# Layer-norm factors of a decoder layer: the inverse root taken as a power on GpSimd instead of a root on ScalarE and a reciprocal on VectorE

## The chip, the core and the metric

One core of one Trainium2 chip runs one launch that computes a whole decoder layer. The metric is device time in microseconds. The engines are named as the profile names them: PE (TensorE), with PEld for its weight loads, DVE (VectorE), ACT (ScalarE), POOL (GpSimd) and SP (SyncE, which issues the DMAs here).

## The reference

Sixteen sequences of 256 tokens with 256 channels go through three blocks with a residual each; each block's input is layer-normalised. The first block (an RWKV time mix and channel mix) has two more norms inside. So five sets of norm factors are needed, each over all 4096 tokens.

```
def _layernorm(x, axis=-1, eps=1e-05):
    m = jnp.mean(x, axis=axis, keepdims=True)
    v = jnp.var(x, axis=axis, keepdims=True)
    return (x - m) / jnp.sqrt(v + eps)
...
    x = x + _L0_attn_ref(_layernorm(x, axis=-1), ...)       # inside: layernorm -> time mix (wkv scan), layernorm -> channel mix
    x = x + _L0_xattn_ref(ctx_1024, _layernorm(x, axis=-1), mask, ...)   # 16 heads, 120 context rows
    x = x + _L0_ffn_ref(_layernorm(x, axis=-1), ...)         # 8-bit weights, 16-bit activations, gelu, 1024 hidden units
```

In the feed-forward block the activations are scaled by the largest magnitude of the whole normalised tensor, and later by that of the whole hidden tensor: two maxima over all partitions.

## The kernel before

The 4096 tokens are 32 tiles of 128 partitions, kept in SBUF (`xs`). The kernel is a row of passes, each a block with one instruction list per engine; all engines meet at the end of each block. Within a block engines wait for each other by semaphores, and each engine works strictly in the order of its list. The passes are: `prepare_pass` (context keys and values, first statistics, and the factors of the first two norms, which follow from each other), `time_mix_pass`, `channel_mix_pass`, `project_pass` (queries; weights of the feed-forward block rounded to whole numbers), `attention_pass`, `hidden_pass` and `output_pass`.

The row statistics of all 32 tiles are ready when a pass begins, so the factors come from a short serial chain on [128, 32] tiles in a buffer `small`. On DVE, `variance` does six steps, of which the last (L136) writes `vpe`, the variance plus epsilon. `root` on ACT takes the square root of it (L118). DVE then takes the reciprocal (L147, or L339 and L347 in `prepare_pass`), sharpens the result by one Newton step (`refine`, L123 to L126), and makes the shift (L149). Each DVE step waits for the one before it by the semaphore `linked`; ACT adds to `rooted`. `prepare_pass` does this twice in a row (the second norm's variance comes from the first's factors), `channel_mix_pass`, `project_pass` and `hidden_pass` once each at their start. What uses the factors comes next: ACT normalises tiles (L456, L730, L1030), or DVE does (L1508).

Other work at those places:
- `prepare_pass`: POOL makes the identity matrix `ident` (L250, L252), for which PE's first transposes wait.
- `channel_mix_pass`: DVE splits the weights `c_wk` (L784, L786) once their DMA has landed; POOL takes differences of neighbouring tokens (`c_diff`, L707) of the first normalised group; DVE mixes with them (L799).
- `project_pass`: POOL fills five pairs of packed buffers (`k_pack` L997, `q_pack` L999) and some constants, then scales and rounds two weight matrices (L1015, L1018), each after DVE has computed their scales (L1066 to L1070). DVE makes the third part of the queries (L1089); SP stores it (L963) and then loads packed rows (L912 and on).
- `hidden_pass`: POOL's list begins with a maximum over all partitions (`largest_of_all`, L1418), whose input `h_one` DVE makes from the factors (L1492 to L1494), and whose output DVE waits for (L1497).

ACT's tables (sets of functions) are loaded as the order of its functions needs them; the compiler places these loads.

Of the kernel before, what the change touches and what calls it, by code (L numbers as in the profile page):

```python
# [12 lines left out]
ALU = mybir.AluOpType  # L13
ACT = mybir.ActivationFunctionType
# [6 lines left out]
P = 128  # L21
# [5 lines left out]
NT = N // P  # L27
# [84 lines left out]
STEPS = 12  # L112


def root(act, out, in_, chain, at):

    act.wait_ge(chain.linked, at)
    act.activation(out, in_, ACT.Sqrt).then_inc(chain.rooted, 1)  # L118


def refine(chain, dve, rstd, t, v):
# [19 lines left out]

def norm_factors(chain, dve, stats, small):

    msum, var, vpe, t, std, rstd, shift = (small[:, i, :] for i in range(7))
    variance(chain, dve, stats, msum, var, vpe, t)
    chain.wait_root()
    chain.link(dve.reciprocal(rstd, std))  # L147
    refine(chain, dve, rstd, t, vpe)
    chain.link(dve.scalar_tensor_tensor(shift, msum, -0.5, rstd, ALU.mult, ALU.mult))  # L149
    return rstd, shift  # L150


NORM_LINKS = VARIANCE_LINKS + 1 + REFINE_LINKS + 1

# [13 lines left out]
def prepare_pass(nc, shared, dram):  # L168


    with ExitStack() as stack:
# [19 lines left out]
        x_in = [m.sem(f"s_x_in{n}") for n in range(LOADS)]  # L191
        ctx_in = [m.sem(f"s_ctx_in{n}") for n in range(STORES)]
        FIRST_ROOT = VARIANCE_LINKS
        SECOND_ROOT = FIRST_ROOT + 1 + REFINE_LINKS + 1 + 3

        def chunks(bank):
            return bank[:, 0:CC * GB * S2].rearrange("p (c s) -> p c s", c=CC)
# [7 lines left out]
        with nc.Block() as block:  # L205
# [41 lines left out]

            @block.gpsimd
            def _(pool):
                pool.memset(ident[:], 0.0).then_inc(s["ident"], 1)  # L250
                pool.wait_ge(s["ident"], 1)
                pool.affine_select(out=ident[:], in_=ident[:], compare_op=ALU.not_equal, fill=1.0, base=0,  # L252
                                   pattern=[[-1, P]], channel_multiplier=1).then_inc(s["ident"], 1)
                pool.memset(decay_row[:], 0.0).then_inc(s["rows"], 1)
                pool.wait_ge(s["decay"], 1)
                pool.wait_ge(s["rows"], 1)
                for c in range(CC):
                    two = slice(c * GB, (c + 1) * GB)
                    pool.tensor_scalar(decay_row[:, two, :], decay_row[:, two, :], decay[:, c:c + 1], None, ALU.add).then_inc(s["rows"], 1)
                pool.wait_ge(s["rows"], 1 + CC)  # L260
                pool.memset(decay_row[:, :, 0:1], NEG_HUGE).then_inc(s["rows_set"], 1)

            @block.scalar
            def _(act):
                act.wait_ge(s["par_in"], 16)
                act.activation(rise[:], par[:, DECAY, :], ACT.Exp).then_inc(s["exp_decay"], 1)

                def high_parts(product):
                    if product == 0:
                        act.wait_ge(s["w_raw_in"], 16 * PRODUCED)  # L270
                        act.wait_ge(s["others"], 1)
                    for c in range(CC):
                        for parts, factor in ((w_now, par[:, TMK + product, c:c + 1]), (w_before, others[:, product, c:c + 1])):
                            act.activation(parts[0][:, product, c, :], w_raw[:, product, c, :], ACT.Copy, scale=factor).then_inc(s["w_hi"], 1)

# [12 lines left out]

                for g in range(G):
                    step(g, g % 2)  # L290
                    if g >= G - PRODUCED - 1 and g < G - 1:
                        high_parts(g - (G - PRODUCED - 1))
                root(act, std, vpe, chain, start + FIRST_ROOT)
                root(act, std_y, vpe_y, chain, start + SECOND_ROOT)

            @block.vector
            def _(dve):
# [38 lines left out]
                dve.wait_ge(s["stats"], NT)  # L336
                variance(chain, dve, stats, msum, var, vpe, t)
                chain.wait_root()
                chain.link(dve.reciprocal(rstd, std))  # L339
                refine(chain, dve, rstd, t, vpe)  # L340
                chain.link(dve.scalar_tensor_tensor(shift, msum, -0.5, rstd, ALU.mult, ALU.mult))

# [1 line left out]
                chain.link(dve.tensor_tensor(var_y, var_y, var, ALU.mult))  # L344
                chain.link(dve.tensor_scalar(vpe_y, var_y, EPS, None, ALU.add))
                chain.wait_root()
                chain.link(dve.reciprocal(rstd_y, std_y))  # L347
                refine(chain, dve, rstd_y, t, vpe_y)
                chain.link(dve.tensor_tensor(shift_y, shift, rstd_y, ALU.mult))
                chain.link(dve.tensor_tensor(rstd_y, rstd, rstd_y, ALU.mult))  # L350
# [2 lines left out]
            def _(pe):  # L353
# [23 lines left out]
                                             start=(k == 0), stop=(k == CC - 1))  # L377
                    last.then_inc(s["v"], 1)

                pe.wait_ge(s["ident"], 2)  # L380
                transposes(0, 0)
                pe.wait_ge(s["w_in"], 2 * 16)
                for g in range(G):
# [266 lines left out]
def channel_mix_pass(nc, shared, dram):  # L650

    with ExitStack() as stack:
# [38 lines left out]
        with nc.Block() as block:  # L691
# [6 lines left out]

            @block.gpsimd
            def _(pool):  # L700
                pool.memset(xn[:, :, :, 0:1], 0.0).then_inc(s["zeros"], 1)

                def difference(g):
# [15 lines left out]

            @block.scalar  # L720
            def _(act):
                root(act, small[:, 4, :], small[:, 2, :], chain, start + VARIANCE_LINKS)
                act.wait_ge(chain.linked, start + NORM_LINKS)

                def normalise(g):
# [197 lines left out]
    return bass.AP(flat.tensor, flat.offset, [list(flat.ap[0]), [4 * HD, H // 2], [3 * HD, 2], [1, HD]])  # L923


def project_pass(nc, shared, dram):


    with ExitStack() as stack:
# [23 lines left out]
        with nc.Block() as block:  # L953
# [37 lines left out]

            @block.gpsimd
            def _(pool):

                for i in range(SLOTTED):

# [22 lines left out]

            @block.scalar  # L1020
            def _(act):
                root(act, small[:, 4, :], small[:, 2, :], chain, start + VARIANCE_LINKS)
                act.wait_ge(chain.linked, start + NORM_LINKS)

                def normalise(g):
# [395 lines left out]
def hidden_pass(nc, shared, dram):  # L1421

    with ExitStack() as stack:
# [19 lines left out]
        with nc.Block() as block:  # L1443
            @block.sync
            def _(sp):
                sp.dma_start(b_in[:], dram["b_in"]).then_inc(s["b_in"], 16)
                sp.dma_start(bias[:], dram["b_out"].to_broadcast([P, C])).then_inc(s["bias"], 16)

            @block.gpsimd
            def _(pool):  # L1450
                largest_of_all(pool, one_largest[:], s["column"], all_largest[:], s["everywhere"])
# [12 lines left out]
            def _(act):  # L1464
                root(act, small[:, 4, :], small[:, 2, :], chain, start + VARIANCE_LINKS)
                act.wait_ge(s["b_in"], 16)
                act.wait_ge(s["ready"], 1)

# [224 lines left out]
def build(nc, dram):  # L1693
# [5 lines left out]
    with ExitStack() as stack:  # L1699
        m = Memory(nc, stack)  # L1700
        shared = {
            "whole": stack,
            "chain": Chain(m.sem("linked"), m.sem("rooted")),
            "xs": m.sb("xs", [P, NT, C]),
            "ident": m.sb("ident", [P, P]),
            "stats": m.sb("stats", [P, NT, 6]),
# [83 lines left out]
```

## Time and profile before

| | |
|---|---|
| median of 3 runs | 974.39 us (972.2 to 980.12) |
| profiled execution: its own time | 976.13 us |
| profiled execution: span | 974.3 us |
| busy in the span | PE 787.0, PEld 600.7, DVE 694.0, ACT 551.3, POOL 128.5 us |
| mean granted TensorE clock | 0.916 of full speed |

The median is that of other executions than the profiled one; its span is the time between first and last instruction on the core. Busy shares are means over passes with different limits, so they do not say what a step at the start of a pass costs; for that one reads the rows around it in order of time.

### The profile page before, as it was taken

How to read it: one execution, taken by the hardware profiler on the slowest of the kernel's cores; microseconds unless marked ns; L12 is line 12 of the kernel's file. 1: busy time of each engine (PE TensorE's matmuls, PEld its weight loads, DVE VectorE, ACT ScalarE, POOL GpSimd, SP SyncE). 2: the span in 40 equal slices, each digit the busy share in tenths (PEclk: the TensorE clock that was granted, in tenths of full speed). 3: DMA queues.
4: the chain of work that ended last, by engine and by line, in shares of the span. 5: the costliest groups of instructions: out<-in, count | busy, mean ns of one | idle time of the engine just before them, and what ended most of it. 6: DMA issues, size and time to landing. Idle time of an engine off the chain costs nothing. (4 is left out here: it accounts for less than half of the span.)

```text
span 974.3 us, 14880 instructions
## 1 busy us (share of the span) xinstructions
PE 787.0 (81%) x5200; PEld 600.7 (62%) x5200; DVE 694.0 (71%) x1112; ACT 551.3 (57%) x867; POOL 128.5 (13%) x100
## 2 busy tenths in 40 slices
PE   4745999999739999999995673499988984985898
PEld 3634888888528778888884331266666642442897
DVE  1372899989686768676754872677888846995797
ACT  1445999986545555445543452155555553775994
POOL 1000000000022201222205950000000002330000
PEclk9976999999869999999997787599999996997899
DMA  9520000000020000000005399859999500000012
GB/s 249 171 72 31 0 1 1 1 1 1 0 97 2 1 0 0 0 0 0 0 1 145 99 139 167 139 52 109 118 118 107 46 2 6 1 0 1 22 65 87
DMA packets 79689, 49.89 MB, mean 51 GB/s; under 512 B 30379, under 2 KB 79019, under 8 KB 79275
## 3 DMA queue, kind: packets, MB, share of 16 engines
q1 hardware_dynamic: 79635, 49.19, 32.3%
q8 instruction: 32, 0.52, 0.3%
q14 instruction: 22, 0.18, 0.1%
HBM read 33.37 MB, written 15.40 MB: 50 GB/s over the span
## 5 line engine op out<-in xcount | busy, mean ns | idle before, releaser
L865 PE MATMUL c_ps_h<-c_xk,c_wk 128*128 128x512 f32 x384 | 97.7, 404 | 19.0 <-DVE c_xk L804 9.6
L1255 DVE TENSOR_REDUCE a_top<-a_ps_s 128x4 f32<-128x480 f32 x128 | 78.5, 651 | 28.4 <-PE a_ps_s L1337 27.0
L865 PEld LDWEIGHTS c_ps_h<-c_xk,c_wk 128*128 128x128 f32 x384 | 69.8, 191 | 44.6 <-DVE c_square L830 20.5
L1236 ACT ACTIVATE a_probs<-a_ps_p 120x512 f32<-120x512 f32 x128 | 70.1, 590 | 42.7 <-PE a_ps_p L1351 42.5
L873 PE MATMUL c_ps_o<-c_wv,c_squares 128*128 128x256 f32 x768 | 94.2, 284 | 0.0
L873 PEld LDWEIGHTS c_ps_o<-c_wv,c_squares 128*128 128x128 f32 x768 | 92.7, 192 | 0.1
L1337 PE MATMUL a_ps_s<-k_pack,q_pack 97*128 97x120 bf16 x512 | 52.7, 232 | 33.0 <-PEq L953 19.2
L1683 PE MATMUL o_ps<-w_out,o_hi 128*128 128x256 f32 x256 | 62.9, 287 | 16.3 <-DVE o_lo L1651 16.2
L757 ACT ACTIVATE c_square<-c_ps_h 128x512 f32<-128x512 f32 x64 | 38.3, 598 | 60.9 <-PE c_ps_h L865 58.1
L1337 PEld LDWEIGHTS a_ps_s<-k_pack,q_pack 97*128 97x128 bf16 x512 | 35.9, 104 | 55.7 <-issue 30.5
L1683 PE MATMUL o_ps<-w_out,o_lo 128*128 128x256 f32 x256 | 61.8, 283 | 0.0
L1683 PEld LDWEIGHTS o_ps<-w_out,o_hi 128*128 128x128 f32 x256 | 49.0, 191 | 18.4 <-DVE o_lo L1651 18.4
L1478 ACT ACTIVATE hidden<-h_ps_h,h_b_in,h_back 128x512 f32 (+1 forms) x64 | 48.4, 784 | 17.8 <-PE h_ps_h L1559 15.7
L830 DVE TENSOR_TENSOR c_square<-c_square,c_ps_h 128x512 f32<-128x512 f32 x64 | 43.3, 685 | 17.4 <-ACT c_square L757 15.2
L1559 PE MATMUL h_ps_h<-h_hi,w_in 128*128 128x512 bf16 x128 | 50.8, 397 | 4.3 <-DVE h_lo L1517 4.3
L1351 PE MATMUL a_ps_p<-q_pack,k_pack 100*120 100x256 bf16 x256 | 50.3, 282 | 4.0 <-DMA q_pack<-a_top_t 1.9
L1559 PE MATMUL h_ps_h<-h_lo,w_in 128*128 128x512 bf16 x128 | 50.6, 395 | 0.0
L1683 PEld LDWEIGHTS o_ps<-w_out,o_lo 128*128 128x128 f32 x256 | 49.0, 192 | 0.0
L1651 DVE SCALAR_TENSOR_TENSOR o_lo<-hidden,out_back,o_hi 128x512 fp32r<-128x512 f32 (+1 forms) x64 | 43.9, 747 | 7.1 <-ACT o_hi L1623 7.1
L1530 DVE TENSOR_REDUCE h_largest<-hidden 128x1 f32<-128x512 f32 (+1 forms) x64 | 41.4, 680 | 10.2 <-ACT hidden L1478 9.9
L834 DVE TENSOR_TENSOR c_squares<-c_square,c_squares 128x512 fp32r<-128x512 f32 x64 | 43.9, 686 | 1.9 <-ACT c_squares L762 1.0
L762 ACT ACTIVATE c_squares<-c_square 128x512 fp32r<-128x512 f32 x64 | 40.0, 625 | 5.3 <-DVE c_square L830 5.3
(261 smaller groups left out, 1806.9 us busy)
## 6 DMA issues: line engine op xcount, KB each, us to landing
q_pack<-q_parts SPq DMA_DIRECT2D x96, 128.0 KB, 6.4
q_parts<-p_q_parts SPq DMA_DIRECT2D x24, 256.0 KB, 6.8
k_pack<-k_parts SPq DMA_DIRECT2D x96, 60.0 KB, 6.6
xs<-in_x SPq DMA_DIRECT2D x4, 1024.0 KB, 12.9
out<-xs SPq DMA_DIRECT2D x16, 256.0 KB, 2.2
k_parts<-s_k_parts SPq DMA_DIRECT2D x6, 480.0 KB, 7.3
s_ctx<-in_ctx SPq DMA_DIRECT2D x2, 960.0 KB, 9.9
context_values<-s_values SPq DMA_DIRECT2D x2, 960.0 KB, 6.2
```

Source lines behind the costliest of these rows:

```text
L830: dve.tensor_tensor(square[:, k % 4, :], square[:, k % 4, :], ps_h[k % 2][:], ALU.mult).then_inc(s["square"], 1)
L834: dve.tensor_tensor(squares[1][:, k - 1, :], square[:, (k - 1) % 4, :], squares[0][:, k - 1, :].bitcast(F32), ALU.subtract).then_inc(s["lo ...
L865: last = pe.matmul(ps_h[h % 2][:], w_k[w_part][:, k, h * P:(h + 1) * P], k_parts[x_part][:, k, :], start=(n == 0 and k == 0), stop=(n == l ...
L873: last = pe.matmul(banks[j // 2][:, (j % 2) * C:(j % 2 + 1) * C], acts[:, k, j * P:(j + 1) * P], weight[:, k, :], start=(n == 0 and k == 0 ...
L1236: act.activation(probs[:, p, :], ps_p[p % 2][0:S2, :], ACT.Exp, scale=HD ** -0.5).then_inc(s["probs"], 1)
L1255: dve.tensor_reduce(top[:, tile, quad * 4:quad * 4 + 4], ps_s[n % 2][:, 0:4 * S2].rearrange("p (h s) -> p h s", h=4), AX.X, ALU.max, negat ...
L1337: last = pe.matmul(ps_s[n % 2][:, j * S2:(j + 1) * S2], q_pack[i][0:Q_ROWS, h, tile * P:(tile + 1) * P], k_pack[i][0:Q_ROWS, h, :], start= ...
L1351: last = pe.matmul(ps_p[p % 2][0:S2, j * T:(j + 1) * T], k_pack[i][0:ALL_ROWS, h, :], q_pack[i][0:ALL_ROWS, h, :], start=True, stop=True)
L1478: act.activation(hidden[:, h, bass.ds(g * GN, GN)], ps_h[h % 4][:], ACT.Gelu, bias=b_in[:, h:h + 1], scale=back[:, h:h + 1]).then_inc(s["g ...
L1559: last = pe.matmul(ps_h[h % 4][:], w_in[:, k, h * P:(h + 1) * P], part[:, k, :], start=(k == 0 and n == 0), stop=(k == CC - 1 and n == 1))
L1651: dve.scalar_tensor_tensor(lo[:, h, :], levels(g, h, h + 1).rearrange("p o t -> p (o t)"), out_back[:, h:h + 1], hi[:, h, :].bitcast(F32), ...
L1683: last = pe.matmul(ps_o[i][t // 2][:, t % 2, :], piece[:, h, t * P:(t + 1) * P], w_out[:, h, :], start=(h == 0 and n == 0 and t % 2 == 0), ...
```

## The change

The root and the reciprocal become one instruction on POOL: `vpe` raised to the power -0.5, by a two-input operation whose second input is a constant tile `minus_half` (filled once at the start). DVE's Newton step stays. In POOL's lists the power stands first in `channel_mix_pass`, `project_pass` and `hidden_pass`, and last in `prepare_pass`. In `project_pass` POOL also waits until the power is done before it fills its buffers. The semaphore for `ident` counts one more.

```
-def root(act, out, in_, chain, at):
-
-    act.wait_ge(chain.linked, at)
-    act.activation(out, in_, ACT.Sqrt).then_inc(chain.rooted, 1)
+def inverse_root(pool, out, in_, minus_half, chain, at):
+
+    pool.wait_ge(chain.linked, at)
+    pool.tensor_tensor(out, in_, minus_half, ALU.pow).then_inc(chain.rooted, 1)
...
     chain.wait_root()
-    chain.link(dve.reciprocal(rstd, std))
     refine(chain, dve, rstd, t, vpe)
...
             @block.gpsimd
             def _(pool):
+                pool.memset(shared["minus_half"][:], -0.5).then_inc(s["ident"], 1)
                 pool.memset(ident[:], 0.0).then_inc(s["ident"], 1)
-                pool.wait_ge(s["ident"], 1)
+                pool.wait_ge(s["ident"], 2)
...
+                inverse_root(pool, rstd, vpe, shared["minus_half"][:], chain, start + FIRST_ROOT)
+                inverse_root(pool, rstd_y, vpe_y, shared["minus_half"][:], chain, start + SECOND_ROOT)
...
             @block.gpsimd
             def _(pool):
+                inverse_root(pool, small[:, 5, :], small[:, 2, :], shared["minus_half"][:], chain, start + VARIANCE_LINKS)
+                pool.wait_ge(chain.rooted, ROOTS_OF_PREPARE + 2)
 
                 for i in range(SLOTTED):
...
             @block.gpsimd
             def _(pool):
+                inverse_root(pool, small[:, 5, :], small[:, 2, :], shared["minus_half"][:], chain, start + VARIANCE_LINKS)
                 largest_of_all(pool, one_largest[:], s["column"], all_largest[:], s["everywhere"])
...
             @block.scalar
             def _(act):
-                root(act, small[:, 4, :], small[:, 2, :], chain, start + VARIANCE_LINKS)
                 act.wait_ge(s["b_in"], 16)
```

On ACT the four loads of the root's table go, and two loads that brought back the table in use before: ahead of the first exponential of `time_mix_pass` (L483) and of the first tanh of `channel_mix_pass` (L767).

POOL's list at the start of `hidden_pass`, before (the first L1418 is a load of POOL code, the second the maximum over partitions; L1459 likewise a load of code and the addition of a bias):

```order
L1184 UNCONDITIONAL_BRANCH
L1449 UNCONDITIONAL_BRANCH [waits barrier_Pool_Activation_PE_DVE_SP_gather]
L1418 ISA
L1418 ISA h_all<-h_one 128x1 [waits h_column]
L1459 ISA
L1459 TENSOR_TENSOR xs<-xs,h_bias 128x1024 [waits h_xhat,h_everywhere,h_bias]
```

and now:

```order
L1186 UNCONDITIONAL_BRANCH
L1451 UNCONDITIONAL_BRANCH [waits barrier_Pool_Activation_PE_DVE_SP_gather]
L118 TENSOR_TENSOR h_small<-h_small,minus_half 128x32 [waits linked]
L1420 ISA
L1420 ISA h_all<-h_one 128x1 [waits h_column]
L1462 ISA
L1462 TENSOR_TENSOR xs<-xs,h_bias 128x1024 [waits h_xhat,h_everywhere,h_bias]
```

The power stands ahead of the code load, and waits for DVE; no code load stands ahead of the power.

POOL's list where `channel_mix_pass` ends and `project_pass` begins, before:

```order
L712 TENSOR_TENSOR xs<-xs,x1s 128x512 x2
L691 UNCONDITIONAL_BRANCH
L992 UNCONDITIONAL_BRANCH [waits barrier_Pool_Activation_PE_DVE_SP_gather]
L997 MEMSET k_pack 4x1920
L999 MEMSET q_pack 1x4096 [waits p_ones]
```

and now:

```order
L711 TENSOR_TENSOR xs<-xs,x1s 128x512 x2
L689 UNCONDITIONAL_BRANCH
L993 UNCONDITIONAL_BRANCH [waits barrier_Pool_Activation_PE_DVE_SP_gather]
L118 TENSOR_TENSOR p_small<-p_small,minus_half 128x32 [waits linked]
L1000 MEMSET k_pack 4x1920 [waits rooted]
L1002 MEMSET q_pack 1x4096 [waits p_ones]
```

The fills, and all that POOL does after them in this pass, now stand behind DVE's variance and the power.

## Rows read from the trace of the kernel before

**Rows 1.** Instructions in time, end of the prepare pass (start us, us, engine, line).

```profile
72.33 0.18 DVE L136 TENSOR_SCALAR small<-small 128x32 f32<-128x32 f32 x1
72.54 0.23 ACT L118 ACTIVATE small<-small 128x32 f32<-128x32 f32 x1 [4.91 <-DVE small L136]
73.26 0.19 DVE L123 TENSOR_TENSOR small<-small 128x32 f32<-128x32 f32 x1
...
79.11 0.48 PE L591 MATMUL t_ps_t<-ident,t_yhat 128*128 128x128 f32 x1 [13.90 <-ACT t_yhat L460]
```

**Rows 2.** The line of the root (L118): durations, and what ended its engine's idle time.

```profile
L118 ACT ACT_TABLE_LOAD  x4: 1283/1283/1283, 66.4 to 805.2; - x4
...
  DVE c_small L136: 0.2, 1
```

**Rows 3.** Time mix by stretch: length, busy of PE, PEld, DVE, ACT, POOL; TensorE clock.

```profile
95.00:117.00 22.00, 22.00 (x104) 17.98 (x103) 18.86 (x14) 20.82 (x27) 0.00 (x0) 1.00 0.00 1
```

**Rows 4.** Instructions in time, time mix and channel mix, ACT's table loads.

```profile
99.90 1.28 ACT L483 ACT_TABLE_LOAD   x1
...
302.84 1.28 ACT L767 ACT_TABLE_LOAD   x1
...
304.89 7.32 PE L873 MATMUL c_ps_o<-c_wv,c_squares 128*128 128x256 f32 x59
```

**Rows 5.** POOL's groups by line and shape: count, busy us, mean ns.

```profile
L707 POOL TENSOR_TENSOR c_diff<-c_xn 128x512 f32<-128x512 f32 x16 | 17.9, 1138 | 169.3 <-ACT c_xn L737 169.3
...
L1018 POOL TENSOR_SCALAR w_out<-p_raw 128x2048 fp32r<-128x2048 f32 x1 | 7.4, 7406 | 0.1
```

**Rows 6.** Instructions in time at the very start, POOL.

```profile
12.27 0.28 POOL L252 TENSOR_SCALAR_AFFINE_SELECT ident<-ident 128x128 f32<-128x128 f32 x1 [11.34 <-issue]
```

**Rows 7.** Instructions in time, start of the channel mix.

```profile
273.57 0.19 DVE L149 SCALAR_TENSOR_TENSOR c_small<-c_small 128x32 f32<-128x32 f32 x1
...
275.52 1.23 DVE L784 CAST c_wk<-c_square 128x2048 fp32r<-128x2048 f32 x1 [1.75 <-DMA c_square<-in_fWk]
...
277.39 2.58 POOL L707 TENSOR_TENSOR c_diff<-c_xn 128x512 f32<-128x512 f32 x1 [6.78 <-ACT c_xn L737]
```

**Rows 8.** Instructions in time, start of the project pass.

```profile
522.15 1.69 POOL L997 MEMSET k_pack<- 4x1920 bf16 x1 [37.09 <-POOLq L691]
...
523.39 0.49 DVE L136 TENSOR_SCALAR p_small<-p_small 128x32 f32<-128x32 f32 x1
...
525.09 2.35 DVE L125 TENSOR_SCALAR p_small<-p_small 128x32 f32<-128x32 f32 x1
```

**Rows 9.** Instructions in time, project pass, rounding of the weights (SPq: SP's DMA issues).

```profile
562.93 3.60 POOL L1015 TENSOR_TENSOR p_raw<-p_raw,p_scale 128x2048 f32<-128x2048 f32 x1 [1.09 <-DVE p_scale L1070]
...
564.79 7.19 DVE L1089 TENSOR_TENSOR p_q_parts<-p_q_rest,p_q_parts 128x512 bf16<-128x512 f32 x2 [0.15 <-ACT p_q_parts L1051]
...
566.62 7.41 POOL L1018 TENSOR_SCALAR w_out<-p_raw 128x2048 fp32r<-128x2048 f32 x1
566.81 5.55 SPq L963 DMA_DIRECT2D q_parts<-p_q_parts  x3
572.41 0.47 SPq L912 DMA_DIRECT2D q_pack<-q_parts  x1
```

**Rows 10.** Instructions in time, start of the hidden pass.

```profile
806.47 0.18 DVE L136 TENSOR_SCALAR h_small<-h_small 128x32 f32<-128x32 f32 x1
...
809.43 0.22 DVE L1494 TENSOR_REDUCE h_one<-h_ends 128x1 f32<-128x64 f32 x1
811.47 0.38 POOL L1418 PARTITION_ALL_REDUCE h_all<-h_one  x1 [29.32 <-issue]
811.88 0.15 DVE L1497 TENSOR_SCALAR h_all<-h_all 128x1 f32<-128x1 f32 x1 [2.23 <-POOL h_all L1418]
```

**Rows 11.** Instructions in time, start of the output pass.

```profile
892.14 0.22 DVE L1637 TENSOR_REDUCE o_one<-h_largest 128x1 f32<-128x64 f32 x1 [0.31 <-PEq L1443]
898.10 0.38 POOL L1418 PARTITION_ALL_REDUCE o_all<-o_one  x1 [22.80 <-issue]
```

More of the change, by code:

```diff
@@ L112, with inverse_root @@
 STEPS = 12
-def root(act, out, in_, chain, at):
-    act.wait_ge(chain.linked, at)
-    act.activation(out, in_, ACT.Sqrt).then_inc(chain.rooted, 1)
+def inverse_root(pool, out, in_, minus_half, chain, at):
+    pool.wait_ge(chain.linked, at)
+    pool.tensor_tensor(out, in_, minus_half, ALU.pow).then_inc(chain.rooted, 1)
 def refine(chain, dve, rstd, t, v):
@@ L142, in norm_factors @@
 def norm_factors(chain, dve, stats, small):
-    msum, var, vpe, t, std, rstd, shift = (small[:, i, :] for i in range(7))
+    msum, var, vpe, t, _, rstd, shift = (small[:, i, :] for i in range(7))
     variance(chain, dve, stats, msum, var, vpe, t)
     chain.wait_root()
-    chain.link(dve.reciprocal(rstd, std))
     refine(chain, dve, rstd, t, vpe)
@@ L150, in norm_factors @@
     return rstd, shift
-NORM_LINKS = VARIANCE_LINKS + 1 + REFINE_LINKS + 1
+NORM_LINKS = VARIANCE_LINKS + REFINE_LINKS + 1
 PRODUCED = 3
@@ L193, in prepare_pass @@
         FIRST_ROOT = VARIANCE_LINKS
-        SECOND_ROOT = FIRST_ROOT + 1 + REFINE_LINKS + 1 + 3
+        SECOND_ROOT = FIRST_ROOT + REFINE_LINKS + 1 + 3
         def chunks(bank):
@@ L249, in _ @@
             def _(pool):
+                pool.memset(shared["minus_half"][:], -0.5).then_inc(s["ident"], 1)
                 pool.memset(ident[:], 0.0).then_inc(s["ident"], 1)
-                pool.wait_ge(s["ident"], 1)
+                pool.wait_ge(s["ident"], 2)
                 pool.affine_select(out=ident[:], in_=ident[:], compare_op=ALU.not_equal, fill=1.0, base=0,
@@ L261, in _ @@
                 pool.memset(decay_row[:, :, 0:1], NEG_HUGE).then_inc(s["rows_set"], 1)
+                inverse_root(pool, rstd, vpe, shared["minus_half"][:], chain, start + FIRST_ROOT)
+                inverse_root(pool, rstd_y, vpe_y, shared["minus_half"][:], chain, start + SECOND_ROOT)
             @block.scalar
@@ L292, in _ @@
                         high_parts(g - (G - PRODUCED - 1))
-                root(act, std, vpe, chain, start + FIRST_ROOT)
-                root(act, std_y, vpe_y, chain, start + SECOND_ROOT)
             @block.vector
@@ L338, in _ @@
                 chain.wait_root()
-                chain.link(dve.reciprocal(rstd, std))
                 refine(chain, dve, rstd, t, vpe)
@@ L346, in _ @@
                 chain.wait_root()
-                chain.link(dve.reciprocal(rstd_y, std_y))
                 refine(chain, dve, rstd_y, t, vpe_y)
@@ L378, in projections @@
                     last.then_inc(s["v"], 1)
-                pe.wait_ge(s["ident"], 2)
+                pe.wait_ge(s["ident"], 3)
                 transposes(0, 0)
@@ L700, in _ @@
             def _(pool):
+                inverse_root(pool, small[:, 5, :], small[:, 2, :], shared["minus_half"][:], chain, start + VARIANCE_LINKS)
                 pool.memset(xn[:, :, :, 0:1], 0.0).then_inc(s["zeros"], 1)
@@ L721, in _ @@
             def _(act):
-                root(act, small[:, 4, :], small[:, 2, :], chain, start + VARIANCE_LINKS)
                 act.wait_ge(chain.linked, start + NORM_LINKS)
@@ L923, in diagonal @@
     return bass.AP(flat.tensor, flat.offset, [list(flat.ap[0]), [4 * HD, H // 2], [3 * HD, 2], [1, HD]])
+ROOTS_OF_PREPARE = 2
 def project_pass(nc, shared, dram):
@@ L993, in _ @@
             def _(pool):
+                inverse_root(pool, small[:, 5, :], small[:, 2, :], shared["minus_half"][:], chain, start + VARIANCE_LINKS)
+                pool.wait_ge(chain.rooted, ROOTS_OF_PREPARE + 2)
                 for i in range(SLOTTED):
@@ L1021, in _ @@
             def _(act):
-                root(act, small[:, 4, :], small[:, 2, :], chain, start + VARIANCE_LINKS)
                 act.wait_ge(chain.linked, start + NORM_LINKS)
@@ L1450, in _ @@
             def _(pool):
+                inverse_root(pool, small[:, 5, :], small[:, 2, :], shared["minus_half"][:], chain, start + VARIANCE_LINKS)
                 largest_of_all(pool, one_largest[:], s["column"], all_largest[:], s["everywhere"])
@@ L1464, in _ @@
             def _(act):
-                root(act, small[:, 4, :], small[:, 2, :], chain, start + VARIANCE_LINKS)
                 act.wait_ge(s["b_in"], 16)
@@ L1703, in build @@
             "chain": Chain(m.sem("linked"), m.sem("rooted")),
+            "minus_half": m.sb("minus_half", [P, NT]),
             "xs": m.sb("xs", [P, NT, C]),
```

## The prediction

> **What bounds the kernel now.** The view by stretches comes first, since it says where a microsecond on ACT or DVE counts. In the time mix PE is busy 22.00 of 22.00 us at the full granted clock [rows 3]: there PE is the bound, and nothing that ACT saves moves the end. The norm factors lie between the passes, and there the rows in order of time show something else: a serial chain with every other engine waiting. Before the time mix PE has idled 13.90 us when its first transpose starts, and what released it is the normalising of ACT that needs the factors [rows 1]. The same holds at the start of the project pass [rows 8] and of the hidden pass, where even a maximum on POOL and DVE's steps behind it hang on the factors [rows 10]. So what is to be weighed is the chain at five places (two in the prepare pass, three at starts of passes), and what POOL does around each of them. The 551 us of ACT as a whole tell nothing here.
>
> **What is removed.** One link of the chain is the stretch from the end of the step that makes `vpe` to the start of the Newton step: 72.33 + 0.18 = 72.51 to 73.26, so 0.75 us [rows 1]. In it are 0.03 us to ACT, a root of 0.23, the way back, and the reciprocal. That is all the change can save per norm by its instructions: 5 x 0.75 = 3.75 us if the new one cost nothing.
>
> Six table loads of 1.28 us go too. Four stood ahead of the root, but what ended ACT's wait there was DVE's L136, 0.2 us later than the load in the channel mix [rows 2], so they lay under DVE's variance steps: nothing to gain. One stood ahead of the first exponential of the time mix, while PE had 22 us of work without a gap; one ahead of the first tanh of the channel mix, with 59 matmuls (7.32 us) starting as ACT comes to that tanh [rows 3, 4]. I put all six at nothing; PE's own work hides the last two.
>
> **What the power costs (D).** No row shows a power on POOL. From below: a plain two-input operation. `c_diff` takes 1.14 us for 512 columns and L1015 3.60 for 2048 [rows 5, 9], so 1.6 ns a column and 0.3 us besides; 32 columns make 0.37 us. From above: POOL works in software steps, and L1018 shows what two simple operations on a column cost there: 7.41 us / 2048 = 3.6 ns, so 1.8 ns each [rows 5]. A power is a logarithm, a product and an exponential. I count it at forty such operations: 32 x 40 x 1.8 ns = 2.3, with 0.3 about **2.6 us**; a hundred give 6.1 us. It is an estimate; 0.37 and 6.1 are the ends I keep. I stay nearer to L1018 than to `c_diff`, because a power can't be one operation. Handing over costs 0.03 us each way as far as rows show it (DVE to ACT [rows 1], POOL's maximum to DVE [rows 10]); I take 0.1 for both. A link is then D + 0.1 instead of 0.75, so D - 0.65 longer: **+1.95 us**.
>
> The Trainium skill (GPSIMD Engine Reference, section Performance pitfalls for Q7 kernels) gives 4 cycles for each step of a dependent chain in fp32. Forty dependent steps on 32 columns at the 1.2 GHz of its specifications would, as an estimate from that page, be 4.3 us, with 0.3 about 4.6; no row here shows such a chain, and by that rule the sum below would be 22 us instead of 12. It is the long rival's side.
>
> **Start.** PE's first transposes wait for `ident`, finished at 12.55 after a long wait for POOL's code [rows 6]. One small fill stands ahead of it now: +0.1 us.
>
> **Prepare pass.** Two links on the path to PE's first transpose of the time mix: 2 x 1.95 = **+3.9 us**, or -0.4 at D = 0.37 (with the 0.1 for hand-over a link is then 0.18 shorter). Nothing covers it; the PE clock has no say, as PE stands still before and after the change.
>
> **Channel mix.** The factors end at 273.76. DVE then waits 1.75 us for the weights' DMA anyway, so the split L784 starts late only if the link grows by more than that: +0.2. The other branch goes over ACT, PE and ACT to POOL's `c_diff`; its first piece took 2.58 us against a mean of 1.14 [rows 5, 7], so it was held 1.44 us. A delay up to that is free; 1.95 costs **+0.5 us**. If the cover were gone the full 1.95 would count.
>
> **Project pass.** Here POOL matters more than DVE. In the trace POOL begins its fills at 522.15, at the pass's start, and collides with DVE: L136 takes 0.49 us instead of 0.18, and L125 2.35 instead of about 0.18 [rows 8, 1]. With POOL waiting for the power, L136 is free and L125 meets the first fill (1.69 us) at most, so DVE's chain itself gets back one or two microseconds. But POOL's list now starts behind the power: L136 ends at 523.57, with D and hand-over 526.27, against 522.15: everything POOL does in this pass is 4.1 us later. Queued behind it are ten fills, the constants, and both scalings and roundings. Does that reach the end? The second pair of L1089 on DVE, two instructions over 512 columns, takes 7.19 us and ends at 571.98, in the middle of POOL's L1018 (566.62 to 574.03); SP's stores sit 5.55 us over them and the loads of packed rows start at 572.41, right behind [rows 9]. So POOL's rounding sets when SP goes on, and SP then issues row after row. POOL had one gap there, 1.09 us waiting for DVE's scale [rows 9], which may take up a part; but DVE's scales themselves wait for POOL's fills, so I count little of it: **+3.8 us** (3.0 to 4.1).
>
> **Hidden pass.** The maximum over partitions began at 811.47 though its input was done at 809.65: it waited 1.8 us for nothing that DVE does. In the output pass the same instruction comes 6.0 us after the pass's start (892.14 to 898.10) with an input done at 892.36 [rows 10, 11]. So a load of POOL's code of 6.0 us stands ahead of it, which now runs under DVE's variance and factors. With the power ahead of it in POOL's list it starts at 806.65 + 0.05 + 2.6 = 809.3, ends at 815.3, against 811.47: **+3.8 us**; 1.6 even at D = 0.37. DVE's own delay of 1.95 is under it.
>
> **Sum.** 0.1 + 3.9 + 0.5 + 3.8 + 3.8 = 12.1 us; in general 4 D + 1.2, and a further D - 2.1 above D = 2.1. From the profiled execution's 976.13 that is 988.2; that execution stands 1.7 above the median of the three runs, and from the median 974.39 it is **986.5 us**.
>
> **The rivals.**
> - *Short power* (D under 1.5; at 0.37). The links gain 0.18 us each, but POOL's late start in the project pass and the code load in the hidden pass remain: 4 x 0.37 + 1.2 = 2.7, so 977.1. For it: 128 x 32 is tiny and POOL's plain operations are short. Against: it needs a power as cheap as an addition.
> - *Long power* (D over 4): code for the power that is not pipelined, or that has to be fetched first. D = 6.1 gives 29.6 us, 1004.0. By the page's 4.6 us it is 22.1 us and 996.5.
> - *The collision in the project pass turns over* (on the not-slower side). L1089 is held because POOL's L1015, started 1.86 us ahead of it (562.93 against 564.79), and then L1018 come first. With POOL 4 us later and DVE's chain less held, L1089 may come first; it does if DVE gains more than 1.86 us on POOL there. SP then goes on up to 5.5 us earlier: 12.1 - 5.5 = 6.6, or 981.0. Against: DVE's scales hang on POOL's fills, so both shift together.
> - *The table loads were on the path* (faster). With the short power and all six loads at 1.28 us: 2.7 - 7.7 = -5.0, so 969.4. The Trainium skill (ScalarE: Activation LUTs, section What ACT_TABLE_LOAD costs) puts a switch at about 2.66 us with a drain; by that it would be 16 us off, an estimate, and 961.1. Against: DVE ended ACT's waits at the root [rows 2], and PE had no gap at the other two [rows 3, 4].
>
> **How the numbers follow.** Chances: the forecast (D from 1.5 to 4) 0.46, short power 0.24, long power 0.22, the collision 0.05, the loads 0.03. A difference of 1% is 9.7 us (about what a measurement of this kernel can tell from no change), which is D = 2.1. Slower by more: 0.30 of the forecast's 0.46 and the long power, 0.52. Within 1%: the forecast's other 0.16, the short power, the collision and half of the loads' case, 0.46. Faster by over 1%: 0.02. The range goes from the short power with 1 us for runs, 976, to D = 6.1, 1004; outside are the loads and about 0.12 of the long power.
>
> **What would show it.** Right: a power of 1.5 to 4 us on POOL; `h_all` beginning 6 us after the power's end; POOL's first fill of the project pass beginning after the power, and the whole rounding some 4 us later; the time mix as long as before. Wrong: a power under 0.6 us or over 6; a code load ahead of the power; L1089 starting ahead of L1015; a PE gap in the time mix that closes with its lost table load.

## The result, and the profile of the changed kernel

The change made the kernel slower: 1002.72 us (median of 4 runs, 999.35 to 1004.2) against 975.32 (median of 4 runs of the kernel before), a ratio of 1.0272 with a 95% interval of 1.022 to 1.0324. The profiled execution took 1001.52 us, its span is 999.7 against 974.3: 25.4 us more. POOL has gained what ACT lost and more; of the page's first part:

```profile
PE 786.0 (79%) x5200; PEld 600.7 (60%) x5200; DVE 692.0 (69%) x1107; ACT 542.6 (54%) x856; POOL 154.2 (15%) x106
```

POOL's busy time grew from 128.5 to 154.2 us, and the view of the power's line says by what (durations in ns: least, median, largest; then first and last start in us):

```profile
L118 POOL TENSOR_TENSOR small<-small,minus_half x2: 5432/5458/5484, 71.4 to 78.8; 128x32 f32<-128x32 f32 x2
L118 POOL TENSOR_TENSOR c_small<-c_small,minus_half x1: 5427/5427/5427, 279.9 to 279.9; 128x32 f32<-128x32 f32 x1
L118 POOL TENSOR_TENSOR p_small<-p_small,minus_half x1: 5439/5439/5439, 535.0 to 535.0; 128x32 f32<-128x32 f32 x1
L118 POOL TENSOR_TENSOR h_small<-h_small,minus_half x1: 5467/5467/5467, 825.3 to 825.3; 128x32 f32<-128x32 f32 x1
```

A power over 32 columns takes 5.43 to 5.48 us. That is D, and the forecast had 2.6.

Where the 25.4 us lie is read from the starts of the passes in the rows in order of time (the prepare pass ends with PE's first transpose, the output pass with the span):

| pass | before, us | after, us | difference | 4D + 1.2 + (D - 2.1), pass by pass, at D = 5.46 |
|---|---|---|---|---|
| prepare, to PE's first transpose | 79.11 | 87.73 | +8.62 | 0.1 + 9.6 |
| time mix | 191.39 | 190.70 | -0.69 | 0 |
| channel mix | 251.64 | 255.11 | +3.47 | 3.4 |
| project | 96.56 | 103.28 | +6.72 | 6.7 |
| attention | 186.54 | 187.00 | +0.46 | 0 |
| hidden | 86.90 | 93.48 | +6.58 | 6.7 |
| output | 82.16 | 82.40 | +0.24 | 0 |

**End of the prepare pass** (start us, us, engine, line), the answer to [rows 1]:

```profile
71.16 0.18 DVE L136 TENSOR_SCALAR small<-small 128x32 f32<-128x32 f32 x1
71.42 5.48 POOL L118 TENSOR_TENSOR small<-small,minus_half 128x32 f32<-128x32 f32 x1 [54.96 <-DVE small L136]
77.01 0.19 DVE L123 TENSOR_TENSOR small<-small 128x32 f32<-128x32 f32 x1 [5.67 <-POOL small L118]
...
87.73 0.47 PE L589 MATMUL t_ps_t<-ident,t_yhat 128*128 128x128 f32 x1 [23.69 <-ACT t_yhat L458]
```

The link from L136's end (71.34) to L123 is 5.67 us where it was 0.75: 0.08 to POOL, 5.48 of power, 0.11 back. Two such links make 2 x 4.92 = 9.8, and PE's gap grew from 13.90 to 23.69, so by 9.79. The table's 8.62 is less because DVE's chain began 1.17 us earlier in this execution (L136 at 71.16 against 72.33). In experiments 8 to 10, whose prepare pass is that of the kernel before, PE's first transpose starts at 75.00, 79.34 and 80.39, so such a shift is within the scatter.

**Start of the channel mix**, the answer to [rows 7]:

```profile
279.93 5.43 POOL L118 TENSOR_TENSOR c_small<-c_small,minus_half 128x32 f32<-128x32 f32 x1 [193.37 <-DVE c_small L136]
...
286.58 1.23 DVE L782 CAST c_wk<-c_square 128x2048 fp32r<-128x2048 f32 x1
...
290.15 2.04 POOL L706 TENSOR_TENSOR c_diff<-c_xn 128x512 f32<-128x512 f32 x2 [4.75 <-ACT c_xn L735]
```

DVE's split of the weights (L782) no longer waits for its DMA: the 1.75 us of cover are used up, and `c_diff` takes 1.02 us a piece instead of 2.58 for the first. Of a link 4.9 us longer, 3.47 reached the pass's end.

**Start of the project pass** and its rounding of the second matrix, the answers to [rows 8] and [rows 9] (the pass starts at 533.54):

```profile
535.04 5.44 POOL L118 TENSOR_TENSOR p_small<-p_small,minus_half 128x32 f32<-128x32 f32 x1 [38.60 <-DVE p_small L136]
540.54 1.69 POOL L1000 MEMSET k_pack<- 4x1920 bf16 x1
541.04 1.23 DVE L125 TENSOR_SCALAR p_small<-p_small 128x32 f32<-128x32 f32 x1
...
567.83 1.29 DVE L1091 TENSOR_TENSOR p_q_parts<-p_q_rest,p_q_parts 128x512 bf16<-128x512 f32 x2 [0.74 <-ACT p_q_parts L1053]
569.35 3.60 POOL L1018 TENSOR_TENSOR p_raw<-p_raw,p_scale 128x2048 f32<-128x2048 f32 x1
...
576.84 12.85 SPq L964 DMA_DIRECT2D q_parts<-p_q_parts  x3
580.25 3.60 POOL L1018 TENSOR_TENSOR p_raw<-p_raw,p_scale 128x2048 f32<-128x2048 f32 x1
580.97 8.34 DVE L1091 TENSOR_TENSOR p_q_parts<-p_q_rest,p_q_parts 128x512 bf16<-128x512 f32 x2 [0.80 <-ACT p_q_parts L1053]
583.95 7.41 POOL L1021 TENSOR_SCALAR w_out<-p_raw 128x2048 fp32r<-128x2048 f32 x1
589.73 0.47 SPq L910 DMA_DIRECT2D q_pack<-q_parts  x1
```

The fills begin 7.00 us after the pass's start instead of 0.01. Two pairs of DVE's L1091, one near each of POOL's two scalings, matter here; they are called the first and the second pair. Before, both came just behind a scaling and were held; the first one, and DVE's work on the second scale behind it, in the kernel before:

```profile
551.29 8.50 DVE L1089 TENSOR_TENSOR p_q_parts<-p_q_rest,p_q_parts 128x512 bf16<-128x512 f32 x2
559.72 2.27 DVE L1066 TENSOR_REDUCE p_largest<-p_raw 128x8 f32<-128x2048 f32 x1
```

Now the first pair slips in ahead of POOL's first scaling and takes 1.29 us; the second pair, 0.72 us behind the second scaling, is held as before and ends at 589.31. SP sits 12.85 us over the stores that wait for it, and goes on at 589.73: 56.19 after the pass's start, against 50.27 in [rows 9].

**Start of the hidden pass**, the answer to [rows 10]:

```profile
825.31 5.47 POOL L118 TENSOR_TENSOR h_small<-h_small,minus_half 128x32 f32<-128x32 f32 x1 [24.58 <-DVE h_small L136]
...
832.90 0.22 DVE L1496 TENSOR_REDUCE h_one<-h_ends 128x1 f32<-128x64 f32 x1
836.75 0.38 POOL L1420 PARTITION_ALL_REDUCE h_all<-h_one  x1 [5.97 <-issue]
837.16 0.15 DVE L1499 TENSOR_SCALAR h_all<-h_all 128x1 f32<-128x1 f32 x1 [4.04 <-POOL h_all L1420]
```

The power ends at 830.78, the maximum begins 5.97 us later though its input was done at 833.12, and DVE waits 4.04 us for it where it waited 2.23.

### The profile page after: what moved, and what is told of

The parts are those of the page before. It is cut to its first block and busy times, and to the rows that moved or that the text cites. A ratio compares the mean times of both kernels' runs of the same rounds, so it can differ in the third digit from the quotient of the medians.

```text
span 999.7 us, 14870 instructions
## 1 busy us (share of the span) xinstructions
PE 786.0 (79%) x5200; PEld 600.7 (60%) x5200; DVE 692.0 (69%) x1107; ACT 542.6 (54%) x856; POOL 154.2 (15%) x106
## 5 line engine op out<-in xcount | busy, mean ns | idle before, releaser
L1480 ACT ACTIVATE hidden<-h_ps_h,h_b_in,h_back 128x512 f32 (+1 forms) x64 | 48.4, 784 | 17.7 <-PE h_ps_h L1561 15.5
## 6 DMA issues: line engine op xcount, KB each, us to landing
xs<-in_x SPq DMA_DIRECT2D x4, 1024.0 KB, 12.1
```

The costliest lines, as they stand in the source:

```text
L1480: act.activation(hidden[:, h, bass.ds(g * GN, GN)], ps_h[h % 4][:], ACT.Gelu, bias=b_in[:, h:h + 1], scale=back[:, h:h + 1]).then_inc(s["g ...
```

## The experiments

The theory: the power's own 5.46 us makes the loss, at each place by the prediction's working. The rivals: the wait for POOL's list order (a loss that would stay with a shorter power), and the table loads or something they stood for.

**1 to 4. One place undone at a time.** In each kernel one pass has ACT's root and DVE's reciprocal back; the other powers stay. The edits, beside the old `root`, are in the prepare pass:

```
-                inverse_root(pool, rstd, vpe, ..., start + FIRST_ROOT)
-                inverse_root(pool, rstd_y, vpe_y, ..., start + SECOND_ROOT)
+                root(act, std, vpe, chain, start + FIRST_ROOT)
+                root(act, std_y, vpe_y, chain, start + SECOND_ROOT)
+                chain.link(dve.reciprocal(rstd, std))
+                chain.link(dve.reciprocal(rstd_y, std_y))
```

and in each of the three others (the `wait_ge` stands in the project pass alone; `True` brings the reciprocal back):

```
-                inverse_root(pool, small[:, 5, :], small[:, 2, :], ..., start + VARIANCE_LINKS)
-                pool.wait_ge(chain.rooted, ROOTS_OF_PREPARE + 2)
+                root(act, small[:, 4, :], small[:, 2, :], chain, start + VARIANCE_LINKS)
-                norm_factors(chain, dve, stats, small)
+                norm_factors(chain, dve, stats, small, True)
```

Expected of the prepare pass:

> The changed kernel with the two norms of the prepare pass taken back to ScalarE's root and VectorE's reciprocal. Theory (the power takes 5.46 us and each pass pays for it by its own chain): the prepare pass, up to the first transpose of the time mix, gets back 8.6 to 9.7 us and begins the time mix at about 79 us; the channel mix (255.1 us), project (103.3) and hidden pass (93.5) stay as long as in the changed kernel; in all 17.5 to 19 us slower than before. Rival (GpSimd's power disturbs other engines in general, by ports or the clock): less than 7 us come back, or the other passes change length by over 1 us.

Of the channel mix:

> The changed kernel with only the norm of the channel mix taken back. Theory (the link was covered for about 1.4 us by the wait for the weights and by the held difference on GpSimd, so the pass pays 3.4): the channel mix takes 251.6 us instead of 255.1, and the kernel is 24 us slower than before. Rival (no cover, each link pays 4.8 us): 250.3 us, and 22.6 us slower than before.

Of the project pass:

> The changed kernel with only the norm of the project pass taken back, and without GpSimd's wait for the power there. Theory (GpSimd's fills and roundings set the pass, and start 6.7 us later behind the power): the project pass takes 96.5 us instead of 103.3, and the kernel is 20.7 us slower than before. Rival (only the factors' chain pays, which gets 1 to 2.4 us back from the collisions with the fills): 2.4 to 3.8 us come back, 99.5 to 101 us, and about 24 us slower than before.

Of the hidden pass:

> The changed kernel with only the norm of the hidden pass taken back. Theory (the load of GpSimd's code for the maximum over partitions, 6.0 us, stood behind the power): the maximum begins 6.2 us after the pass's start instead of 12.9, the hidden pass takes 86.9 us instead of 93.5, and the kernel is 20.8 us slower than before. Rival (only the link pays, 4.8 us): 88.7 us, and 22.6 us slower than before.

Measured (ratios to the kernel before; the pass that was undone, and the same pass in the three others):

| undone | ratio | 95% | that pass, us | in the others | before |
|---|---|---|---|---|---|
| prepare (PE's gap) | 1.0173 | 1.0131 to 1.0216 | 13.89 | 23.68 | 13.90 |
| channel mix | 1.0239 | 1.0189 to 1.0288 | 251.49 | 254.96 to 255.06 | 251.64 |
| project | 1.021 | 1.0151 to 1.027 | 97.44 | 102.34 to 103.26 | 96.56 |
| hidden | 1.0189 | 1.0146 to 1.0232 | 85.99 | 92.88 to 94.21 | 86.90 |

PE's first transpose with the prepare pass undone, the one row that stands for them:

```profile
78.52 0.48 PE L599 MATMUL t_ps_t<-ident,t_yhat 128*128 128x128 f32 x1 [13.89 <-ACT t_yhat L468]
```

Each place gives back what it had cost, within 1 us: 9.8 us of PE's gap, 3.6, 5.8 and 7.5 us against the changed kernel. No other pass answers by more than its scatter; the widest is that of the attention pass, which has no power in any kernel and takes 185.54 to 188.89 us in these four. Against 1.0272 the four ratios gain 0.0099, 0.0033, 0.0062 and 0.0083, which add up to 0.0277. So the loss is the sum of four places that do not touch each other. Runs scatter by a few us, and of the four intervals only that of the prepare pass lies wholly below the changed kernel's, so the lengths of the passes say more than the ratios. In the project pass 0.9 us of the 6.7 were not given back; experiment 9 shows where these lie.

**5. Half of the power.** POOL raises only 16 of the 32 columns; the other half of the factors starts from 1.0 and is left to one Newton step, so its values are another computation's.

```
+    half = NT // 2
+    pool.memset(out[:, half:], 1.0).then_inc(chain.rooted, 1)
     pool.wait_ge(chain.linked, at)
-    pool.tensor_tensor(out, in_, minus_half, ALU.pow).then_inc(chain.rooted, 1)
+    pool.tensor_tensor(out[:, 0:half], in_[:, 0:half], minus_half[:, 0:half], ALU.pow).then_inc(chain.rooted, 1)
```

> The changed kernel with the power taken of only 16 of the 32 columns; the other 16 start from 1.0 (so half of the norm factors are left to one Newton step). Theory (the power costs by the column, 0.16 us each and 0.3 besides, and the passes pay as in the prediction's formula): a power takes 2.9 us, the hidden pass 91.0 us (before 86.9, changed 93.5), the project pass 100.7 (96.6, 103.3), the channel mix 252.4 (251.6, 255.1), and the kernel is 13.6 us slower than before instead of 27. Rival (a cost per instruction, such as code fetched at each call): a power of over 5 us still, pass lengths as in the changed kernel, 27 us slower.

Measured: a ratio of 1.0141 (1.01 to 1.0182), which is 13.7 us over the kernel before (9.7 to 17.7); the medians are 14.6 apart. The power of this kernel at the start of the hidden pass:

```profile
820.61 2.94 POOL L120 TENSOR_TENSOR h_small<-h_small,minus_half 128x16 f32<-128x16 f32 x1 [1.39 <-DVE h_small L138]
```

At 2.90 to 2.96 us of power PE's gap is 18.64, the channel mix 253.12, the project pass 100.63 and the hidden pass 91.21. The list order, the wait of the fills and the absence of ACT's loads are as in the changed kernel; besides D only a fill of 0.11 us ahead of each power differs, and about half of the loss is gone. The prediction's formula at D = 2.92 gives 4 x 2.92 + 1.2 + 0.8 = 13.7; that it meets the ratio to a tenth is luck, given the interval.

**6. The table loads put back.** ACT takes the five roots again, into a buffer that nobody reads, beside POOL's powers; one of the five stands for all:

```
+                act.wait_ge(chain.linked, start + VARIANCE_LINKS)
+                act.activation(small[:, 4, :], small[:, 2, :], ACT.Sqrt)
```

> The changed kernel with ScalarE's five roots put back beside the powers, results unused and nobody waiting for them, so that the four loads of the root's table and the two that bring the earlier table back return. Theory (all six loads lie under other work): all passes within 0.5 us of the changed kernel, 27 us slower than before. Rival (the loads were worth something): the time mix, counted from its first transpose to its end, 0.7 to 1.3 us longer than the changed kernel's 190.7, the channel mix 1.3 us longer than 255.1, up to 7.7 us in all.

Measured: 1.0264 (1.0222 to 1.0305), against 1.0272 without them. The time mix, which holds the load ahead of its first exponential (L485), is 190.61 us long against 190.70, the channel mix 254.94 against 255.11. The rows of three of the loads, in order of time:

```profile
107.85 1.28 ACT L485 ACT_TABLE_LOAD   x1
...
278.19 1.28 ACT L726 ACT_TABLE_LOAD   x1 [9.89 <-PEq L442]
...
313.85 1.28 ACT L771 ACT_TABLE_LOAD   x1
```

They are there, and cost nothing that shows: the intervals of the two ratios leave room for a few us, but no pass with a load put back is longer than in the changed kernel by more than 0.1 us (the project pass is 1.7 us shorter, at 101.61).

**7. The power by itself.** In the prepare pass, long before its factors, POOL runs powers over 1, 8, 16, 32 and 64 columns, a product over 32 columns, and a power on 16 partitions only, each after the one before; nothing reads them.

```
+                for n in (1, 8, 16, 32, 64):
+                    probe(pool.tensor_tensor(probe_out[:, 0:n], probe_in[:, 0:n], probe_exp[:, 0:n], ALU.pow))
+                probe(pool.tensor_tensor(probe_out[:, 0:32], ..., ALU.mult))
+                probe(pool.tensor_tensor(probe_out[0:16, 0:32], ..., ALU.pow))
```

> The changed kernel with eight more operations on GpSimd in the prepare pass, where it is idle: powers of 1, 8, 16, 32 and 64 columns on 128 partitions, a multiplication of 32 columns, and a power of 32 columns on 16 partitions. Theory (software that works through the columns one after the other, 16 partitions to a core): 0.4, 1.6, 2.9, 5.4 and 10.6 us, 0.37 us for the multiplication, and 5.4 us for 16 partitions. Rival (a fixed cost at each call): all powers near 5.4 us. Second rival (the cost goes by elements): 16 partitions take about 1 us.

POOL's groups by line and shape (count, busy us, mean ns):

```profile
L276 POOL TENSOR_TENSOR s_probe_out<-s_probe_in,s_probe_exp 128x64 f32<-128x64 f32 x1 | 10.5, 10549 | 0.1
L276 POOL TENSOR_TENSOR s_probe_out<-s_probe_in,s_probe_exp 128x32 f32<-128x32 f32 x1 | 5.4, 5425 | 0.1
L278 POOL TENSOR_TENSOR s_probe_out<-s_probe_in,s_probe_exp 16x32 f32<-16x32 f32 x1 | 5.4, 5417 | 0.1
...
L276 POOL TENSOR_TENSOR s_probe_out<-s_probe_in,s_probe_exp 128x16 f32<-128x16 f32 x1 | 2.9, 2900 | 0.1
...
L276 POOL TENSOR_TENSOR s_probe_out<-s_probe_in,s_probe_exp 128x8 f32<-128x8 f32 x1 | 1.7, 1657 | 0.1
...
L276 POOL TENSOR_TENSOR s_probe_out<-s_probe_in,s_probe_exp 128x1 f32<-128x1 f32 x1 | 0.6, 593 | 0.1
...
L277 POOL TENSOR_TENSOR s_probe_out<-s_probe_in,s_probe_exp 128x32 f32<-128x32 f32 x1 | 0.3, 252 | 0.1
```

From 1 to 64 columns (10.549 - 0.593) / 63 = 0.158 us a column and 0.43 besides; a product over the same 32 columns takes 0.25 us in all. The first of the powers, over one column, takes 0.59 us and starts 0.09 us behind the fill ahead of it, so no fetch of code shows for it, and 16 partitions cost what 128 do. The price goes with the columns and is not a fixed one; what POOL does in 158 ns on a column, no run here shows.

**8. POOL's code fetched early, without the change.** The kernel before, with a maximum over partitions that nobody reads at the end of POOL's lists of the attention and of the hidden pass. The attention's lines stand for both:

```
+                pool.wait_ge(warmed, 1)
+                wait(pool, s["v_block"], B - 1)
+                pool.partition_all_reduce(warm[1][:], warm[0][:], P, bass.bass_isa.ReduceOp.max).then_inc(warmed, 1)
```

> The kernel before, with an unused maximum over partitions at the end of GpSimd's list in the attention pass and in the hidden pass, so that the code for it is loaded while GpSimd is idle there. Theory (a load of 6.0 us stands ahead of each maximum): in the output pass the maximum begins 0.5 us after the pass's start instead of 6.0, which brings 5.5 us, and in the hidden pass it begins right after its input, 1.8 us earlier: 7.3 us faster than before. Rival (the wait is part of the maximum itself): no change.

Measured: 0.9943 (0.9915 to 0.997), 969.47 us against 974.93, so 5.5 us by the medians; the 7.3 expected lie inside the interval. Between the profiled executions the hidden pass is 1.76 us shorter and the output pass 5.15. The maxima in POOL's rows in order of time, the unused one in front:

```profile
784.25 0.38 POOL L1227 PARTITION_ALL_REDUCE a_warm<-a_warm  x1 [6.18 <-issue]
...
805.66 0.35 POOL L1424 PARTITION_ALL_REDUCE h_all<-h_one  x1 [21.03 <-DVE h_one L1503]
...
886.61 0.35 POOL L1424 PARTITION_ALL_REDUCE o_all<-o_one  x1 [10.65 <-DVE o_one L1646]
```

What ends POOL's wait is now DVE's input and no longer the issue: `h_all` begins 4.51 us after the pass's start (801.15) instead of 6.23, and `o_all` 0.32 us after `o_one` began (886.29) instead of 5.96 [rows 10, 11]. So an earlier call of the same function takes away the 6 us behind the power, as long as no addition of the bias stands between the two calls: in the kernel before, the maximum of the hidden pass stands ahead of these additions, and the output pass waits for its own all the same. That the wait is a load of code is read from POOL's list, where one stands at that place.

**9 and 10. POOL's list in the project pass, and a version that beats both.** The kernel before, with two of the five pairs of fills moved behind the roundings; then the same with the early code of experiment 8. `EARLY` is 3, `SLOTTED` 5; what is left out between are the constants, the scalings and the roundings. SP's waits follow: it loads the first rows after three pairs of fills instead of five.

```
-                for i in range(SLOTTED):
+                for i in range(EARLY):
                     fill(i)
...
+                pool.wait_ge(s["ints"], 2)
+                for i in range(EARLY, SLOTTED):
+                    fill(i)
```

> The kernel before, with one edit in the project pass: the fills of two of the four packed strips move on GpSimd's list from ahead of the weight roundings to behind them, so that the roundings begin about 7 us earlier there (the two fills that move took 3.6 us each by L1000's rows). If GpSimd's list sets the end of the project pass, as the measured +6.7 us of the changed kernel with a power ahead of the fills says (4.1 us in GpSimd's start and more), the pass (96.6 us) gets some 3 to 4 us shorter and the ratio is about 0.996. The rival: the pass is set by VectorE's list and the strips' transfers, so that the roundings' order is worth nothing: 96.6 us within 0.5 and a ratio of 1.000. A third way: the strips filled late hold their own transfers up, and the pass is longer by as much as they come late.

(The expectation miscounts: two of five pairs move, and a pair takes 1.69 + 3.51 = 5.2 us, `k_pack` and `q_pack` together.)

> The kernel before with the late fills and with the unused maximum over partitions that brings GpSimd's code in early (in the attention and the hidden pass). The parts lie in different passes, so they add: 5.6 us from the early code, plus what the late fills give (0 to 4): 965 to 970 us, a ratio of 0.990 to 0.994, faster than the kernel before and the changed one. Rival: the parts take from each other, 0.994 or above.

Measured: late fills 0.9962 (0.9943 to 0.9981), 970.84 us against 974.38; both together 0.9897 (0.9869 to 0.9925), 964.66 us, faster than the kernel before by 9.7 us, with the whole interval below 1, and the fastest here. The first one's project pass is 5.96 us shorter, more than the 3 to 4 expected, while its runs gain 3.5 (1.9 to 5.6 by the interval): executions of one kernel scatter by a few us in other passes. The two pairs are 10.4 us of POOL's time, but POOL then waited 4.55 us for DVE's first scale, and its second rounding began 6.07 us earlier than before. Late fills in the rows in order of time, DVE's held pair, POOL's second rounding, and SP going on (this pass starts at 522.52):

```profile
559.10 7.18 DVE L1099 TENSOR_TENSOR p_q_parts<-p_q_rest,p_q_parts 128x512 bf16<-128x512 f32 x2 [0.15 <-ACT p_q_parts L1061]
560.93 7.41 POOL L1025 TENSOR_SCALAR w_out<-p_raw 128x2048 fp32r<-128x2048 f32 x1
...
566.72 0.47 SPq L912 DMA_DIRECT2D q_pack<-q_parts  x1
```

| kernel | second pair ends, after the pass's start | project pass |
|---|---|---|
| late fills | 43.76 | 90.60 |
| late fills, early code | 44.86 | 92.20 |
| before | 49.84 | 96.56 |
| changed, project undone | 49.83 | 97.44 |
| changed | 55.77 | 103.28 |

In all five DVE's second pair ends 5.35 or 5.36 us after the start of POOL's second rounding; the rows with the project pass undone, whose pass starts at 533.20:

```profile
575.85 7.18 DVE L1098 TENSOR_TENSOR p_q_parts<-p_q_rest,p_q_parts 128x512 bf16<-128x512 f32 x2 [0.15 <-ACT p_q_parts L1060]
...
577.67 7.41 POOL L1027 TENSOR_SCALAR w_out<-p_raw 128x2048 fp32r<-128x2048 f32 x1
```

From that moment the pass lasts another 45.8 to 47.6 us in the twelve traces of this case. So POOL's rounding sets the moment, in both directions: of the 6.72 us that the changed kernel loses here, 5.93 are POOL's late start, all given back with the project pass undone, and the other 0.8 (like the 0.9 of experiment 3) are no more than the rest of the pass scatters by. SP's first loads of rows do not set the pass: in the changed kernel they begin earlier (36.08 us after its start against 38.14), and the pass is longer.

## Why the prediction was wrong, step by step

The direction and the places were right, the size was not: 12.1 us forecast, 25.4 in the span and 27.4 in the runs. The long rival came true, which had stood at 0.22 with 1004.0 us as its end.

- **What the power costs: the step that failed.** The term was D, "I count it at forty such operations", 2.6 us. It measured 5.46. At 158 ns a column against 1.8 ns an operation that is 88 operations, near the hundred that the working had as its upper end. Forty had no row behind it: the price of one operation came from L1018, their number was a guess, and 2.6 lay between two ends that were a factor of sixteen apart. The argument that the value lies nearer to L1018 than to `c_diff` only said that it is not one operation. The Trainium skill (GPSIMD Engine Reference, section Performance pitfalls for Q7 kernels) counts 4 cycles for each step of a dependent chain; 158 ns are 190 cycles at the 1.2 GHz of that page's specifications, so by its rule 47 such steps, an estimate. With the forty of the prediction it gave 4.6 us, nearer than L1018's price did, and the trace does not contradict it.
- **The link**: 0.75 us before, 5.67 now, of which 0.19 is handing over, for which I took 0.1.
- **Table loads at nothing**: held. Experiment 6 puts them back for no time, so that rival falls.
- **Start, +0.1**: not seen. `ident` is done at 12.05 against 12.55, since POOL's wait ahead of it was 0.56 us shorter in this execution; a tenth cannot be told from that.
- **Prepare, two links with no cover**: 2 x (D - 0.65) is 9.6, PE's gap grew by 9.79.
- **Channel mix, 1.44 us of cover**: of a link 4.86 us longer (279.85 to 285.46, less 0.75) 3.47 arrive, so the cover was 1.39.
- **Project, POOL's late start**: the mechanism was as told, but that the formula's D + 1.2 = 6.7 meets 6.72 is in part luck. The 1.09 us gap that I counted at little was all taken up: the second rounding begins 50.41 after the start against 44.48, 5.93 later for a start 6.99 later. The reason given, that DVE's scales wait for POOL's fills, did not hold for the second scale: DVE came to it as its held first pair ended (559.72), and that pair is no longer held. The 0.8 us beyond the 5.93 are scatter of the rest of the pass (experiment 9).
- **Hidden, a code load behind the power**: 5.97 us from the power's end to `h_all` against the 6.0 told; the pass lost 6.58 against D + 1.2 = 6.7. The Trainium skill (GPSIMD Engine Reference, section Instruction dispatch) gives some 6 us for the first call of freshly loaded code; the trace agrees, with 5.97, and experiment 8 shows that it can be spent earlier.
- **The collision that turns over**: half of it happened, and gave the 1.1 us of that gap. The first pair of L1091 went ahead of POOL's scaling, as that rival had it, but the second pair was still 0.72 us behind, and the pass's length follows the second. The price of 5.5 us rested on the second pair, and its condition was not met there.

With the measured D the formula gives 4 x 5.46 + 1.2 + 3.4 = 26.4, between the span's 25.4 and the runs' 27.4; the four places add up to 9.79 + 3.47 + 6.72 + 6.58 = 26.6, and experiment 5 fits the formula at a second D.

## What to carry to other kernels

When one unknown price multiplies through the whole sum, as D did five times here, its number of steps needs a row or a page as much as the price of a step; without either, take the range's middle and say so, rather than a value near the lower end. Moving a link of a serial chain to another engine puts it into that engine's list, and whatever stands behind it (fills, a code fetch) starts later by the whole link, even where the link itself has cover. And an engine's list is worth reordering by who waits for it: two pairs of fills moved behind the roundings and an early fetch of code gave 9.7 us, more than all that the change could have saved (3.75).

## What the runs showed of the hardware

The power's time goes by columns and not by partitions: 5.42 us on 16 partitions, 5.43 on 128. A one-column power takes 0.59 us.

A running power did not hold DVE's two-input step. In experiment 7 powers run on POOL from 16.64 to 43.90, but for the product's 0.25 us, and DVE's step with two inputs in SBUF (L338) takes 0.66 us in all five places, as the same step (L321) does in the kernel before while POOL is idle. Two of the five:

```profile
30.07 0.66 DVE L338 TENSOR_TENSOR s_k_parts<-s_k_rest,s_k_parts 128x480 bf16<-128x480 f32 x1 [1.58 <-ACT s_k_parts L306]
...
38.48 5.42 POOL L278 TENSOR_TENSOR s_probe_out<-s_probe_in,s_probe_exp 16x32 f32<-16x32 f32 x1
40.57 0.66 DVE L338 TENSOR_TENSOR s_k_parts<-s_k_rest,s_k_parts 128x480 bf16<-128x480 f32 x1 [1.59 <-ACT s_k_parts L306]
```

POOL's scaling and rounding, also from SBUF, hold a like step of DVE (L1091) for 8.34 us for the two pieces, against 1.29 unhindered. The Trainium skill (SBUF — State Buffer, section SBUF: two separate sides) says that a GpSimd operation which reads SBUF and a two-input one of VectorE exclude each other for the whole instruction. The scaling's rows agree with that: the first piece of the second pair ends 0.55 us after the scaling does. The rounding's agree in part, as the second piece ends 2.05 us before the rounding's own end. The power's do not, and the measurement decides; what sets them apart (32 columns against 2048, or how seldom the power reads) was not tried.
